# Filling products on TensorE during the first attention pass, and the two sums of squares added on GpSimd

## What was changed

`keep_busy` puts 24, 12 and 6 products of 128x512 into the bank PG in steps 12, 13 and 14 of iteration -2; nothing reads them. GpSimd adds the second half of `ssum` onto the first, so that `ssq` multiplies one half where it multiplied two; `ssq` moves behind the second gate product of step 1.

```diff
 def ssq():
-    pe.wait_ge(sg["sum_done"], SUMS * c)
+    pe.wait_ge(sg["sum_whole"], c)
     ...
     for j in range(NT):
-        for n in range(2):
-            last = mm(PX[0][:, j:j + 1], ssum[:, n, j * P:(j + 1) * P], ones[:, :],
-                      start=n == 0, stop=n == 1)
+        last = mm(PX[0][:, j:j + 1], ssum[:, 0, j * P:(j + 1) * P], ones[:, :], start=True, stop=True)
     last.then_inc(sg["ssq_done"], 1)
+
+def keep_busy(n):
+    pe.wait_ge(sg["mod_done"], 4)
+    for _ in range(n):
+        mm(PG[:, :], win[:, 0, 0, 0:P], win[:, 0, 0, :], start=True, stop=True)

 # TensorE, step hm
     if f:
         gate_up(hm, 0)
-    if prev and hm == 1:
-        ssq()
+    if i_is(i, -2) and hm in (12, 13, 14):
+        keep_busy((24, 12, 6)[hm - 12])
     if a1 and hm == 12:
         t1(0)
         t1(1)
     ...
     if f:
         gate_up(hm, 1)
+    if prev and hm == 1:
+        ssq()

 # GpSimd
+def add_halves():
+    pool.wait_ge(sg["sum_done"], SUMS * c)
+    G.tensor_tensor(ssum[:, 0, :], ssum[:, 0, :], ssum[:, 1, :], ALU.add).then_inc(sg["sum_whole"], 1)
     ...
     if prev and hm == 1:
+        add_halves()
         root("rms", 2, c - 1, RMS * (c - 1) + 1)
```

More of the change, by code:

```diff
@@ L169, in adaln_block @@
             "gate_done", "silu_done", "up_done", "hid_ready", "hid_hi", "hid_sq", "hid_lo", "sum_done",
-            "proj_done", "ticked", "ssq_done", "rms", "y_free", "out_added", "x1_stored",
+            "proj_done", "ticked", "sum_whole", "ssq_done", "rms", "y_free", "out_added", "x1_stored",
             "ln1_root", "ln2_root", "rms_root")}
```

## The computation

```python
mod = (silu(c) @ wmod).reshape(2, 6, 1, 512);  sa, ca, ga, sb, cb, gb = mod      # ga, gb kept at least 0.25 in size
x1  = x + ga * RGLRU(layernorm(x) * (1 + ca) + sa)
h   = layernorm(x1) * (1 + cb) + sb
gate, up = split(h @ ternary(w_gate_up).T)       # 2 x 2048 hidden
hid = silu(gate) * up
hn  = hid * rsqrt(mean(hid * hid) + eps)         # over the 2048 hidden
out = x1 + gb * (hn @ ternary(w_proj).T)         # ternary: per 64 weights, sign times mean size
```

## Where the time went without the edit

| what | before |
|---|---|
| time, median of 3 | 2064.11 us |
| the profiled execution's own time | 2066.16 us |
| its span | 2064.5 us |
| granted TensorE clock, mean | 0.957 |
| TensorE busy (matmul) | 1907.9 us, 92% |
| VectorE busy | 1562.0 us, 76% |
| ScalarE busy | 1116.4 us, 54% |
| GpSimd busy | 405.3 us, 20% |

### Its profile

How to read it: one execution, slowest core, us unless ns; L and a number is a source line. 1 busy time by engine, 2 the same in 40 slices (tenths; PEclk the granted TensorE clock), 3 DMA queues, 4 the chain that set the end, 5 groups by cost and what they waited for, 6 DMA issues and landing times.

```text
span 2064.5 us, 27273 instructions
## 1 busy us (share of the span) xinstructions
PE 1907.9 (92%) x9190; PEld 926.2 (45%) x9190; DVE 1562.0 (76%) x2465; ACT 1116.4 (54%) x1754; POOL 405.3 (20%) x425
## 2 busy tenths in 40 slices
PE   6551689999999999999999999999999999999996
PEld 4431334444444444444444444444444444444443
DVE  6859888786969687877879696868778796968532
ACT  5574574737464554647373745546473737455431
POOL 3322302121111112121211111121212111112211
PEclk9665799999999999999999999999999999999998
DMA  6421022332423242424223232323242232323232
GB/s 208 157 67 31 31 67 57 92 62 71 80 83 69 63 91 51 102 51 99 63 68 74 81 71 80 73 65 88 51 101 62 70 72 81 71 61 72 62 72 51
DMA packets 74344, 155.84 MB, mean 75 GB/s; under 512 B 8769, under 2 KB 16961, under 8 KB 74306
## 3 DMA queue, kind: packets, MB, share of 16 engines
q0 software_dynamic: 27136, 83.90, 21.3%
q1 hardware_dynamic: 47170, 71.46, 10.0%
HBM read 54.67 MB, written 33.55 MB: 43 GB/s over the span
## 4 chain that ended last, share of the span: by engine, by line
PE 79%; ACT 5%; DVE 2%; issue 2%; DMA 1%; ACTq 0%; POOL 0%; POOLq 0%; DVEq 0%
PE PU L460 20%; PE PG L460 20%; PE Y L470 20%; PE PX L323 9%; PE PX L400 8%; ACT ev L601 3%; PE PX L483 1%; PE PX L374 1%; ACT ra L643 1%; DMA hid<-sqr 1%; ACT rb L645 1%; DVE rfg L1098 0%; ACT sqr L719 0%; ACT hr L716 0%; DVE q_sum L889 0%
## 5 line engine op out<-in xcount | busy, mean ns | idle before, releaser
L460 PE MATMUL PG<-h,wgu 128*128 128x512 f16 x2048 | 491.7, 380 | 0.4 <-ACT hid L709 0.4
L460 PE MATMUL PU<-h,wgu 128*128 128x512 f16 x2048 | 486.0, 380 | 2.4 <-DVE wgu L962 2.0
L470 PE MATMUL Y<-wpr,hr 128*128 128x512 bf16 x2048 | 486.3, 381 | 0.0
L716 ACT ACTIVATE hr<-hb 128x512 f16<-128x512 f32 x256 | 160.5, 627 | 358.8 <-DVE hb L1152 358.5
L709 ACT ACTIVATE hid<-PG 128x512 f32<-128x512 f32 x256 | 151.6, 592 | 375.2 <-PE PG L460 375.0
L460 PEld LDWEIGHTS PG<-h,wgu 128*128 128x128 bf16 x2048 | 196.8, 98 | 250.0 <-DVE h L1011 23.6
L470 PEld LDWEIGHTS Y<-wpr,hr 128*128 128x128 f16 x2048 | 201.1, 98 | 240.3 <-issue 3.5
L460 PEld LDWEIGHTS PU<-h,wgu 128*128 128x128 bf16 x2048 | 200.7, 99 | 236.3 <-DVE wgu L962 2.9
L1152 DVE TENSOR_TENSOR hb<-PU,hid 128x512 f32<-128x512 f32 x256 | 176.1, 688 | 167.6 <-PE PU L460 166.7
L1307 POOL TENSOR_TENSOR tick<-tick 128x1 f32<-128x1 f32 x128 | 66.5, 519 | 921.6 <-ACT sqr L719 820.3
L1157 DVE TENSOR_TENSOR hr<-hb,hr 128x512 f16<-128x512 f32 x256 | 174.2, 681 | 47.0 <-ACT hr L716 47.0
(11 more groups left out here) (183 smaller groups left out, 2428.3 us busy)
## 6 DMA issues: line engine op xcount, KB each, us to landing
hid<-sqr POOLq DMA_DIRECT2D x128, 512.0 KB, 4.5
z<-in_L_attn_x_dram SPq DMA_DIRECT2D x32, 512.0 KB, 4.0
x1n<-in_L_attn_x_dram SPq DMA_DIRECT2D x32, 512.0 KB, 4.1
out_dram<-x1n SPq DMA_DIRECT2D x32, 512.0 KB, 2.8
sqr<-in_L_ffn_w_gate_up_dram SPq DMA_DIRECT2D x32, 256.0 KB, 3.7
out_dram<-yb POOLq DMA_DIRECT2D x16, 512.0 KB, 5.5
out_dram<-ev POOLq DMA_DIRECT2D x16, 512.0 KB, 7.3
sqr<-in_L_ffn_w_proj_dram SPq DMA_DIRECT2D x16, 256.0 KB, 3.4
```

Source lines behind the costliest of these rows:

```text
L460: last = mm(bank[:, :], wgu[:, k, up * H + hm * P:up * H + (hm + 1) * P], h2[:, p, k, :], start=k == p == 0, stop=k == KD - 1 and p == 1)
L470: last = mm(Y[j][:, :], hr[:, hm % 4, p, j * P:(j + 1) * P], wpr[:, hm, :], start=hm == p == 0, stop=hm == HM - 1 and p == 1)
L716: A(hr[:, hm % 4, 0, :], hb[:, hm % 2, :], ACT.Copy).then_inc(sg["hid_hi"], 1)
```

## On the chip

The kernel needs nearly the same time, 0.44% less.

| what | before | after |
|---|---|---|
| time, median | 2063.53 us (5 runs) | 2055.49 us (2054.72 to 2056.77, 5 runs) |
| ratio to before, 95% interval | | 0.9956 [0.9944, 0.9969] |
| the profiled execution's own time | 2066.16 us | 2054.72 us |
| its span | 2064.5 us | 2053.1 us |
| granted TensorE clock, mean | 0.957 | 0.960 |

The change makes the kernel 8.0 us faster by the medians, 0.44% by the ratio.

A forecast was written before the change was run, and what follows sets the result against it. After the start TensorE was taken to set the time. From 2064.1 us, less 12.7 us in the loop tails, plus 4.5 us at the start, it forecast 2056 us, range 2049 to 2063.

The forecast's parts named there:

- 0.85 us on each of 15 tails: Sum of squares in the loop: halving its TensorE products takes 0.85 us from each tail, 12.7 us in all.
- 16 products: Sum of squares in each loop tail: the products before the change, 1.70 us from their start to the next gate product.
- the addition would be hidden by the later place: Loop tails: GpSimd's addition, about 1.3 us, is hidden because the products stand one gate product, 1.73 us, later.
- The last tail: End of the kernel: TensorE already waits for the last DMA; the addition costs what the halved products return, nothing gained.
- 4.5 us of loss: Start of the kernel: everything after hangs on the input products, so the filling products make the start 4.5 us longer.
- 2 us at the 24 filling products: Start, ahead of the turns: the turns finish about 3.5 us later; ScalarE, which reads them later, loses 2 us.
- 4 less 1.6 at the 12: Start, directly ahead of the input products: the fillers cost about 4 us and return 1.6 through shorter input products.
- nothing at the six: Start, ahead of the gates: these filling products fall in ScalarE's casts and cost nothing.
- The way to a slower kernel that the prediction named: Clock doesn't rise for fillers, costing 8 and 5 us; half of 12.7 us vanishes in VectorE waits: 2071 us; slower 0.06.

## Afterwards

### Why the prediction was right, and where its sizes were off

The main cause of the 8.0 us is that TensorE, which sets the time in the loop, multiplies half as much for the sum of squares, and that GpSimd's addition is hidden behind the later place; the filling products give about a third of it back. With the sum and its later place alone, without filling products, the kernel took 2050.61 us beside 2064.25 before, 13 us less by the ratio 0.9936; with the filling products alone it took 2068.39, about 4 us more. Together that is 9 us by the ratios, as the changed kernel's 0.9956 says. With the later place alone, and both halves still multiplied by TensorE, the kernel took 2061.25 us, 10.6 us above the kernel that halves them as well.

The prediction put 0.85 us on each of 15 tails, the ends of a chunk's feed-forward in the loop, with GpSimd's addition hidden. A regular tail became 0.80 us shorter (112.16 against 112.96 us from one to the next): 12.0 us instead of 12.7. What it called 16 products are the trace's records of eight, which leaves the halving right. The products with the column of ones themselves went from 1.70 to 0.81 us, 0.89 less; the other 0.09 us are lost 7 us later, where one of the output products starts 0.32 us after the one before it instead of 0.22. What it waits for was not followed up.

That the addition would be hidden by the later place was the step with the least room. It held in 14 of the 15 tails: in the first the addition ended 0.70 us before TensorE needed it. In the tenth it failed: GpSimd issued the last DMA of the sum 1.2 us late, as it does in the kernel before, the addition took 2.17 us, and TensorE waited 1.17 us for it. With the products put back to the old place TensorE waited 0.97 us for GpSimd in nearly every tail, and the kernel took 2071.48 us, slower than before. Halving the work alone would have lost.

The Trainium skill, "GPSIMD Engine Reference", section 4.1 (Engine selection), gives an elementwise addition to VectorE, because GpSimd takes about twice as long with two inputs. The traces agree: the addition of a 128x512 f32 tile took 1.25 to 2.17 us on GpSimd (median 1.36), and VectorE's products of two tiles of that shape took 0.69. By that rule the sum would go to VectorE; no run here tried that.

Not foreseen was what the place alone returns: with the products of both halves merely moved the kernel took 2061.25 us beside 2064.25 (ratio 0.9988 [0.9979, 0.9998]). In the trace of the kernel before three tails were late, by 2.8 us together; with the place alone none is. One showed a wait of 0.61 us for the DMA that adds the last pair. Right behind it the granted clock was 0.50 for 3.3 us, and the next tail was late by 1.78 us, the largest piece. In the changed kernel these are gone too, and its own late tail takes 1.3 us back: 1.5 us are left that the sum had no term for.

The last tail was put at nothing, and it was nothing: TensorE waited 1.35 us longer for the addition and spent 1.38 us less on the products.

For the start the prediction had 4.5 us of loss: 2 us at the 24 filling products, 4 less 1.6 at the 12, nothing at the six (4.4, rounded up). The traces show 1.93, 1.74 and nothing; at the first gate product of the feed-forward it is 3.6 us. The 24 were sized right: they ran from 104.72 to 111.61 with the clock rising from 1.2 to 2.4 GHz at about 108, and ScalarE began on the turns 2.3 us after it was free. The term that was mis-sized is the 12: they took 3.26 us, not 4, since the clock rose within them, and the input products behind them went from 12.03 to 10.52 us, 1.5 returned. But the 12 stood on the path with their whole length, and 1.74 us of it was lost. The clock that the 24 had raised was back at 1.2 GHz ahead of the 12, after 5.7 us in which TensorE waited for VectorE's next weights. The way to a slower kernel that the prediction named, a clock that stays low for the filling products, did not come.

The Trainium skill, "TensorE: Matmul & The Clock Gate", Part 1, states that products of 512 columns start every 426.7 ns at the lower clock and every 215.7 ns at the higher. The trace agrees at both: the first of the 24 start 0.43 us apart, and in the loop eight take 1.73 us, 0.216 us each.

The rival to this account, that the filling products return more than they take because the engine is faster behind them, falls with two runs: taken away from the changed kernel they leave it at 2050.61 instead of 2055.49 us, and put into the kernel before they make it slower by 2.5 to 6.2 us.

So 2056 against the 2055.49 measured is partly luck. The misses lay on opposite sides: 0.7 us too much gain in the regular tails, against 0.9 us too much loss at the start and the 1.5 us from the late tails. In the traces start and loop together are 10.0 us shorter, where the forecast had 8.2; the medians say 8.0, the ratio 9.1 (6.4 to 11.6). One difference stays open: ahead of the filling products, at the same weight transposes, the three kernels with GpSimd's addition stand at 101.74 to 102.19 us and the three without it at 103.22 to 104.12, one execution of each. No run shows why, and one or two of the 13 us may lie there.

### What to carry to other kernels

Work taken off the limiting engine counts in every round of the loop, but only if its replacement on another engine is ready in time: here the same addition, with one gate product between, came with a kernel 13 us faster (2.5 to 3 of them from the place alone), and lost 7 us without it. None of the three groups of filling products paid. The 12, put directly ahead of work that waits for nothing else, took 3.26 us and returned 1.5. The clock that the 24 raised was gone again after a wait of 5.7 us, before there was long work to use it. The six fell into a wait for ScalarE, cost nothing and returned nothing. No run shows a place where such products would pay. And a short wait of the limiting engine can cost more than its length: 0.61 us of waiting in one tail of the kernel before was followed by 3.3 us at the lower clock, which cost 1.7 us more.

### What the runs showed of the hardware

A product of a 128x128 f32 tile with a single column costs TensorE about 0.2 us at 2.4 GHz (four in 0.81 us, eight in 1.70): as much as a product with 512 columns of f16 (0.216 us). The weight loads of these f32 tiles (186 ns at least) run beside the products in the trace.

GpSimd's addition of a 128x512 f32 tile took 1.25 us at the end, where VectorE stood idle, 1.55 us in the first tail of the loop and 1.35 to 1.37 us in most others, beside VectorE's work. The longest took 2.17 us; a VectorE subtraction of 128x512 that ran at the same time took 1.75 us, where it took 0.68 in the first tail. That the two engines slow each other was not tried.

The wait of 0.61 us ahead of single-column products was followed by a lower clock in the kernel before (0.50 from 1413.3 to 1416.6 us). In the changed kernel a wait of 1.17 us at the same tail was not: the clock stayed at 1.00. There half as many single-column products followed it; which of the differences decides was not tried.
